# Value projection by four heads and layer norm 1 of the second batch placed between the head steps of attention

## The edit

- V is projected by groups of four heads (256 columns). Only the first group of the first batch stays in the lead-in; the groups after it, the Q and K of the next group and, in the first batch, layer norm 1 and the transposes of the second batch are cut into pieces by a table and laid into the first 37 slots of every 40. Two PSUM banks (4 and 5) take the jobs in turn.
- The second batch has no lead-in of its own: its normalised, transposed rows go to HBM (`xns`) during the first batch's head steps and come back into `xlnT` late in them.
- Layer norm 1's subtract and multiply, and the last multiply of layer norm 2, are on GpSimd. The copy of the transposed tiles out of PSUM is on ScalarE.
- The loads and stores of the residual in the output projection are of one 128 x 512 tile each, with a semaphore each, where they were of eight tiles.
- The first two blocks' rows for the feed-forward part and its first weights are loaded during the second batch's head steps; those of the third and fourth block are loaded a block earlier. At the turns between its layers TensorE waits for the last input tile only before the matmuls that read it.

```diff
+def projection_table():
+    bank_user = {4: ("a", 7), 5: ("b", 7)}
+    h, ktile = 0, TT
+    for b in range(BPC):
+        for g in range(4):
+            gn = b * 4 + g + 1
+            if gn >= NG:
+                continue
+            jobs = [(k, gn * 8 + j) for j in range(8) for k in "ab"] + [("v", gn * 8 + j) for j in range(8)]
+            if b == 0 and g < 2:
...             (a transpose job ("t", ktile) after every third)
+            total = 8 * len(jobs)
+            first = 4 if b == 1 and g == 0 else 0
+            width = NF - first
...             (8 pieces of each job spread evenly over the width slots)
@@ sync_prog
+                for K in ending(b, u, "t"):
+                    sy.wait_ge(xl_done, K + 1)
+                    sy.dma_start(out=xns[K - TT], in_=xst[K % 2][:, :]).then_inc(xst_st[K % 2], 16)
...
-            sy.dma_start(out=x1t[1], in_=xT[b, :, 512:1024].rearrange("(o p) n -> p o n", p=128)).then_inc(x1_in[1], 16)
+            for ot in range(8):
+                load_x1(b, 1, ot)
...
-            if nb >= 2:
-                sy.wait_ge(u_mm, 32 * (nb - 1))
-                sy.dma_start(out=xl2[nb % 2][:, :, :], in_=xls[b, :, nbo * 1024:(nbo + 1) * 1024]...
+            if nb == 1 or nb == 2:
+                b1, nbo1 = divmod(nb + 1, 2)
+                sy.wait_ge(u_mm, 32 * nb)
...
+                sy.dma_start(out=xl2[(nb + 1) % 2][:, :, :], in_=xls[b1, :, nbo1 * 1024:(nbo1 + 1) * 1024]...
@@ pool_prog
+        def norm1(K):
+            g.wait_ge(rs_done, K + 1)
...
+            g.tensor_scalar(out=xn[K % 2][:, :], in0=xt[xt_slot(K)][:, :], scalar1=mv[:, K % 4, 0:1],
+                            scalar2=rs[:, K % 4:K % 4 + 1], op0=ALU.subtract, op1=ALU.mult).then_inc(xn_done, 1)
...
+            for u in range(NU):
+                if b == 0:
+                    for K in before_t(u, 2):
+                        norm1(K)
...             (then the masks of slot u)
@@ pe_prog
+        def projections(b, u):
+            for kind, n, m0, m1 in PIECES.get(b * NU + u, []):
+                _, bank, prev = JOBS[(kind, n)]
+                if m0 == 0:
+                    bank_free(*prev)
+                if kind == "a":
+                    rope_half(n, n % 8, 0, bank, m0, m1)
+                elif kind == "b":
+                    rope_half(n, n % 8, 1, bank, m0, m1)
+                elif kind == "v":
+                    values(n, bank, m0, m1)
+                else:
+                    transposes(n, bank, m0, m1)
...
         for b in range(BPC):
             if b > 0:
                 t.wait_ge(x1_done, 32 * b)
-                t.wait_ge(xo_done, 32 * b - 8)
-            transposes(b * TT)
-            t.wait_ge(wv_in, 16 * (b + 1))
-            for k in range(TT):
...             (the values of all heads)
-            for r in range(8):
-                rope_mm(b, r, 0, 16)
...
+                    projections(b, u)
...
-                    if ot == 0:
-                        if li == 0:
-                            t.wait_ge(ga_done, 32 * (nb + 1))
+                    if li == 0 and ot == 0:
+                        t.wait_ge(ga_done, 32 * nb + 31)
...
+                        if ot == 0 and ic == 31:
+                            if li == 0:
+                                t.wait_ge(ga_done, 32 * nb + 32)
@@ act_prog
+                    for W in ending(b, u - 1, "v"):
...
+                        value_out(W, JOBS[("v", W)][1])
```

More of the change, by code:

```diff
@@ L55, with ending, before_t @@
 NSLOT = len(AV_UPTO)
[L58 to L62, removed]
+def projection_table():
+    bank_user = {4: ("a", 7), 5: ("b", 7)}
+    h, ktile = 0, TT
+    jobs_of, pieces = {}, {}
+    for b in range(BPC):
[5 more added lines that the diff above has]
+            if b == 0 and g < 2:
+                out = []
+                for i, job in enumerate(jobs):
+                    out.append(job)
+                    if i % 3 == 2:
+                        out.append(("t", ktile))
+                        ktile += 1
+                jobs = out
+            total = 8 * len(jobs)
+            first = 4 if b == 1 and g == 0 else 0
+            width = NF - first
+            base = b * NU + g * GSL + first
+            done = 0
+            for k, n in jobs:
+                bank = 4 + h % 2
+                m = 0
+                while m < 8:
+                    slot = done * width // total
+                    m1 = m
+                    while m1 < 8 and done * width // total == slot:
+                        m1 += 1
+                        done += 1
+                    pieces.setdefault(base + slot, []).append((k, n, m, m1))
+                    m = m1
+                jobs_of[(k, n)] = (base + slot, bank, bank_user[bank])
+                bank_user[bank] = (k, n)
+                h += 1
+    return jobs_of, pieces
+JOBS, PIECES = projection_table()
+ENDING = {}
+for _job, _row in JOBS.items():
+    ENDING.setdefault(_row[0], []).append(_job)
+def ending(b, u, kind):
+    return [n for k, n in ENDING.get(b * NU + u, []) if k == kind]
+def before_t(u, early):
+    return [K for K in range(TT, 2 * TT) if max(0, JOBS[("t", K)][0] - early) == u]
 def diag_before(s):
@@ L127, in build_program @@
     asb = lambda n_, sh_, dt: aes.enter_context(nc.sbuf_tensor(n_, sh_, dt))
-    xlnT = asb("xlnT", [128, 8, N], BF16)
-    wqk = [asb(f"wqk{i}", [128, 8, 256], BF16) for i in range(2)]
+    xlnT = asb("xlnT", [128, TT, 8, 128], BF16)
+    wqkv = [asb(f"wqkv{i}", [128, 8, 256], BF16) for i in range(3)]
     sca = contextlib.ExitStack()
@@ L147, in build_program @@
[L147 to L161, removed]
+    scb.enter_context(nc.sbuf_tensor("pr_lo", [128, 4 * 1024], BF16))
+    xlo1 = scb.enter_context(nc.sbuf_tensor("xlo1", [128, 8, 512], BF16))
+    xb = scb.enter_context(nc.sbuf_tensor("xb", [128, 4, 512], BF16))
@@ new lines, in build_program @@
+    sq = scb.enter_context(nc.sbuf_tensor("sq", [128, 4, 512], BF16))
+    m2 = scb.enter_context(nc.sbuf_tensor("m2", [128, 512], F32))
+    rst = scb.enter_context(nc.sbuf_tensor("rst", [128, 512], F32))
+    dtm = scb.enter_context(nc.sbuf_tensor("dtm", [128, 2, 512], F32))
+    scb.close()
+    scc = contextlib.ExitStack()
+    xt_hi = [scc.enter_context(nc.sbuf_tensor(f"xt{i}", [128, D], F32)) for i in (2, 3)]
+    scc.close()
+    asb("scratch", [128, RP * 1024 + 4 * 512 + 2048 + 1024], BF16)
@@ L162, in build_program @@
     cosv = asb("cosv", [128, N], F32)
     sinv = asb("sinv", [128, N], F32)
+    qk0 = asb("qk0", [128, 4, N], BF16)
+    wo = asb("wob", [128, 8, D], BF16)
+    scx = contextlib.ExitStack()
+    scx.enter_context(nc.sbuf_tensor("V_lo", [128, TT * 256], BF16))
+    xlo0 = scx.enter_context(nc.sbuf_tensor("xlo0", [128, 8, 512], BF16))
+    scx.close()
+    V = [asb(f"V{i}", [128, TT, 256], BF16) for i in range(2)]
+    att = asb("att", [128, 8, N], BF16)
+    scl = contextlib.ExitStack()
+    xt_lo = [scl.enter_context(nc.sbuf_tensor(f"xt{i}", [128, D], F32)) for i in (0, 1)]
@@ L164, in build_program @@
+    xn = [scl.enter_context(nc.sbuf_tensor(f"xn{i}", [128, D], BF16)) for i in range(2)]
+    xst = [scl.enter_context(nc.sbuf_tensor(f"xst{i}", [128, D], BF16)) for i in range(2)]
+    scl.close()
+    x1a = asb("x1a", [128, 8, 512], F32)
+    qk1 = asb("qk1", [128, 4, N], BF16)
     aes.close()
-    x1t = [qk[i][:, :, :].bitcast(F32).rearrange("p a (m n) -> p (a m) n", m=2) for i in range(2)]
+    xt = xt_lo + xt_hi
+    xlo = [xlo0, xlo1]
+    qk = [qk0, qk1]
+    x1t = [x1a[:, :, :], qk1[:, :, :].bitcast(F32).rearrange("p a (m n) -> p (a m) n", m=2)]
@@ L178, in build_program @@
     fes.close()
-    c_tab = sem("c_tab")
+    c_scl = sem("c_scl")
+    c_tab = [sem(f"c_tab{i}") for i in range(4)]
+    c_id = sem("c_id")
     c_msk = sem("c_msk")
     c_dve = sem("c_dve")
-    wv_in = sem("wv_in")
     wo_in = sem("wo_in")
@@ L186, in build_program @@
     wk_in = sem("wk_in")
-    xt_in = [sem(f"xt_in{i}") for i in range(2)]
+    wv_in = sem("wv_in")
+    xt_in = [sem(f"xt_in{i}") for i in range(4)]
     st_done = sem("st_done")
@@ L194, in build_program @@
     xl_done = sem("xl_done")
+    xst_st = [sem(f"xst_st{i}") for i in range(2)]
+    xln_in = [sem(f"xln_in{i}") for i in range(4)]
     v_mm = sem("v_mm")
@@ L208, in build_program @@
     nm_done = sem("nm_done")
-    x1_in = [sem(f"x1_in{i}") for i in range(2)]
+    x1_in = [[sem(f"x1_in{i}_{o}") for o in range(8)] for i in range(2)]
     o_mm = sem("o_mm")
@@ L219, in build_program @@
     xo_done = sem("xo_done")
-    x1_st = [sem(f"x1_st{i}") for i in range(2)]
+    x1_st = [[sem(f"x1_st{i}_{o}") for o in range(8)] for i in range(2)]
     xl_st = [sem(f"xl_st{i}") for i in range(2)]
@@ L239, in sync_prog, with load_x, spread @@
     def sync_prog(sy):
+        def load_x(K):
+            b, k = divmod(K, TT)
+            sy.dma_start(out=xt[xt_slot(K)][:, :], in_=xr[b, k * 128:(k + 1) * 128, :]).then_inc(xt_in[xt_slot(K)], 16)
+        def spread(G, g, pos):
+            j = pos
```

(203 more changed lines are left out.)

389 lines of the change are left out of this document (191 added, 198 removed).

## The computation

```python
x = x + attn(layernorm(x))          # causal, rotary embedding on Q and K, then Wo
h = layernorm(x)
h = silu(h @ w1.T * s1) * (h @ w2.T * s2)     # 1024 -> 4096
h = gelu(h @ h1.T * sh1)                      # 4096 -> 4096
h = gelu(h @ h2.T * sh2)                      # 4096 -> 4096
x = x + h @ w3.T * s3                         # 4096 -> 1024
```

## Where the time went without the edit

| what | value |
|---|---|
| time, median of 3 runs | 6691.47 us (6444.96 to 6923.78) |
| time of the profiled execution | 6455.16 us |
| its span, slowest of 8 cores (6428.5 to 6453.6) | 6453.6 us |
| PE (TensorE matmul) busy | 5914.8 us, 92% |
| ACT (ScalarE) busy | 1105.4 us, 17% |
| DVE (VectorE) busy | 898.9 us, 14% |
| POOL (GpSimd) busy | 470.3 us, 7% |
| chain of waits that ended last | PE 86%, DVE 4%, issue 3%, ACT 3%, DMA 2% |

### Profiler output for the unedited kernel

How to read it: one execution, slowest core, us unless ns; L and a number is a source line. 1 busy time by engine, 2 the same in 40 slices (tenths; PEclk the granted TensorE clock), 3 DMA queues, 4 the chain that set the end, 5 groups by cost and what they waited for, 6 DMA issues and landing times.

```text
span 6453.6 us, 67828 instructions; the slowest of 8 cores (6428.5 to 6453.6 us)
## 1 busy us (share of the span) xinstructions
PE 5914.8 (92%) x28257; PEld 2621.8 (41%) x28800; DVE 898.9 (14%) x1034; ACT 1105.4 (17%) x1281; POOL 470.3 (7%) x827
## 2 busy tenths in 40 slices
PE   5777568877999999999999999999999999999999
PEld 2223222233444444444444444444444444444444
DVE  3544444533100000010000001100000011000000
ACT  1456215552100000011000000100000011000000
POOL 0112001210100000010000000100000011000000
PEclk9888788988999999999999999999999999999999
DMA  4111421125544344554443445544444455444445
GB/s 100 39 25 42 137 67 24 27 73 133 78 78 79 72 79 77 113 86 77 79 78 73 79 76 130 77 77 78 76 75 79 93 113 81 74 78 76 74 79 111
DMA packets 150474, 510.03 MB, mean 79 GB/s; under 512 B 20384, under 2 KB 44960, under 8 KB 112544
## 3 DMA queue, kind: packets, MB, share of 16 engines
q0 software_dynamic: 81648, 386.01, 34.5%
q1 hardware_dynamic: 68528, 119.65, 5.7%
HBM read 832.84 MB, written 41.94 MB: 136 GB/s over the span
## 4 chain that ended last, share of the span: by engine, by line
PE 86%; DVE 4%; issue 3%; ACT 3%; DMA 2%; SPq 1%; DVEq 0%; ACTq 0%; another core or an unknown queue 0%
PE PS L571 55%; PE PS L550 14%; PE PS L584 7%; PE PS L405 2%; PE PS L430 2%; ACT pr L623 2%; PE PS L489 2%; PE PS L458 2%; PE PS L437 2%; DVE rec L721 1%; SPq L264 1%; PE PS L523 1%; DMA qk<-xT 1%; DMA xt<-xr 1%; DVE dtm L770 1%
## 5 line engine op out<-in xcount | busy, mean ns | idle before, releaser
L571 PE MATMUL PS<-hA,hwb 128*128 128x512 bf16 x8028 | 1760.1, 379 | 15.1 <-DVE hA L799 6.4
L571 PE MATMUL PS<-hB,hwb 128*128 128x512 bf16 x8028 | 1760.1, 379 | 14.5 <-ACT hB L671 5.8
L571 PEld LDWEIGHTS PS<-hA,hwb 128*128 128x128 bf16 x8192 | 801.3, 98 | 973.9 <-issue 8.3
L571 PEld LDWEIGHTS PS<-hB,hwb 128*128 128x128 bf16 x8192 | 801.3, 98 | 973.3 <-issue 7.7
L623 ACT ACTIVATE pr<-PS 128x1024 bf16<-128x1024 f32 (+3 forms) x640 | 533.6, 896 | 438.6 <-PE PS L489 436.9
L806 DVE SCALAR_TENSOR_TENSOR x1w<-PS,s3v,x1w 128x1024 f32<-128x1024 f32 x32 | 41.1, 1284 | 3957.5 <-PE PS L584 3957.5
L550 PE MATMUL PS<-xl,w1b 128*128 128x512 bf16 x2009 | 467.8, 383 | 54.5 <-DMA xl<-xls 50.7
L550 PE MATMUL PS<-xl,w2b 128*128 128x512 bf16 x2006 | 459.6, 379 | 2.2
L584 PE MATMUL PS<-hA,hwb 128*128 128x512 bf16 x2007 | 440.5, 379 | 8.3 <-ACT hA L671 6.1
L671 ACT ACTIVATE hA<-PS,sh2v 128x1024 bf16<-128x1024 f32 x128 | 142.6, 1114 | 1632.2 <-PE PS L571 1632.2
L671 ACT ACTIVATE hB<-PS,sh1v 128x1024 bf16<-128x1024 f32 x128 | 142.6, 1114 | 1569.6 <-PE PS L571 1569.6
(11 more groups left out here) (65 smaller groups left out, 1826.4 us busy)
## 6 DMA issues: line engine op xcount, KB each, us to landing
hwb<-h1w POOLq DMA_DIRECT2D x128, 1024.0 KB, 7.7
hwb<-h2w POOLq DMA_DIRECT2D x128, 1024.0 KB, 7.7
w1b<-w POOLq DMA_DIRECT2D x128, 256.0 KB, 3.8
w2b<-w POOLq DMA_DIRECT2D x128, 256.0 KB, 3.8
hwb<-w POOLq DMA_DIRECT2D x32, 1024.0 KB, 9.2
xt<-xr SPq DMA_DIRECT2D x32, 512.0 KB, 3.6
qk<-rr SPq DMA_DIRECT2D x512, 32.0 KB, 1.9
qk<-xT SPq DMA_DIRECT2D x8, 2048.0 KB, 10.4
```

Source lines behind the costliest of these rows:

```text
L571: ins = t.matmul(PS[:, bk + hf, :], hwb[K % 2][:, ic * 128:(ic + 1) * 128], src[:, ic * 1024 + hf * 512:ic * 1024 + hf * 512 + 512], start ...
```

## On the chip

Run time went down by 5.5%.

The changed kernel is faster. It took 6113.65 and 6116.57 us, the kernel before 6444.96 to 6462.53 us: the ratio on record is 0.9453, 95% interval 0.9366 to 0.9541 (the times printed here give 0.946 to 0.949). (In the other four of its six runs the cores of one or both dies were granted a lower clock, so the median of all six, 6769.35 us, says nothing of the change, and every time and row here, of either kernel, is from other runs, cores or stretches.) The profile after is from another execution of the same kernel, which took 6113.21 us with a span of 6111.7 us on its slowest core; there PE is busy 5886.5 us (96%), ACT 1135.4, DVE 812.8 and POOL 674.2.

What follows compares the result with a forecast made beforehand. TensorE was taken to wait in head-step gaps, lead-ins, output projections and for feed-forward rows. Minus 186, 82, 35, 46, 45, plus 50 and 15 gave minus 329, from 6454 to about 6125 us; predicted 6120, range 6020 to 6320.

Steps and rivals of the forecast that it cites:

- the six stages: Lead-in -82 us, first head steps +50, first output projection with second lead-in -221, second head steps +15, second output projection -46, feed-forward -45.
- The second lead-in goes: Between the batches: minus 186 us; its 106 us of TensorE work lands in the first head steps, plus 50.
- The second head steps take three quarters of a value projection: Second batch's head steps: about 45 us of added work, mostly absorbed by 97 us of gaps, plus 15.
- The term that was mis-sized: First head steps: about 458 us of TensorE work, filled to nine tenths, takes about 500 us, plus 50.
- The first lead-in at 110 us: Start of kernel: GpSimd norms at 2.7 us a tile, 43 us for sixteen, fit into 110 us; minus 82.
- The output projections at 85 and 90 us: After each batch's head steps: no longer waiting for eight tiles at a time, minus 35 and minus 46 us.
- 45 us of row loads off the feed-forward part: Feed-forward part: TensorE's idle 50.7 us for rows is nearly all prefetched away, minus 45 us.
- The strongest way to the other side: Two banks and GpSimd norms before masks stall 320 slots by 1.2 us, 380 us: about 6500 us; slower by over 2%: 0.02.

## Afterwards

### Why the prediction was right

The kernel took 6113.65 us where 6120 us were forecast. The main cause of the measured 342 us is that TensorE no longer stands half idle in two lead-ins and two output projections: the first lead-in fell from 191.7 to 107.1 us, first output projection and second lead-in together from 306.9 to 72.1, the second output projection from 137.1 to 71.9, and the head steps that took the work in grew by only 65.5 and 10.2 us. Three parts were priced by runs. With the second batch's lead-in taken out from between the head steps again the changed kernel took some 32 us more; with the output projections' transfers of eight tiles put back, 34 to 37 us more; and ScalarE's order of work in the lead-in, changed in the kernel before with two more row buffers, took some 100 us off it. They need not add up. What is left (values moved off the lead-ins, norms on GpSimd, earlier loads) no run took apart.

That the time came within 7 us of the forecast is in part luck: the six stages missed their terms by -2.6, +15.5, -13.8, -4.8, -19.2 and +12.0 us, which nearly cancel.

- *The second lead-in goes, minus 186 us, for plus 50 in the first head steps.* Right in sum, but the prediction gave the whole to the placement between head steps. With the second lead-in put back in sequence, in its new form, the kernel took 6142.17 and 6149.53 us: the placement alone is worth some 32 us. The larger part is the new form of the lead-in, which in sequence cost 116.1 us. In the old lead-ins TensorE waited 74.6 and 74.4 us for VectorE's norms. The old one ran at 6.90 us a tile in a loop: ScalarE took a tile's reciprocal root only after it had copied out an earlier tile's values, and norm, transposes and the next value matmuls waited for it. Taking the root first, with four row buffers, brought the old kernel's period to 4.73 us and its time to 6348.57 us, some 100 us less, with all values still in the lead-ins; four row buffers alone left it at 6.90 us.
- *The second head steps take three quarters of a value projection, about 45 us, into their gaps, plus 15.* Right in size: the second head steps grew by 10.2 us. With the second lead-in put back in sequence both head steps, with the values in them, took 447 us, where the kernel before took 448 and 449 without, though TensorE's busy time in them was 29 and 30 us more (about 1% of the matmuls are missing from the trace before). The gaps were not the ones that the prediction named, short waits for exponentials: in the first head steps of the kernel before TensorE waited 39 us for exponentials and 56 us for VectorE's rotations of Q and K, most of it for the PSUM bank that they free. The first head steps by their four groups of heads, before and then after (length, then busy time of PE, PEld, DVE, ACT and POOL, granted clock, share of the DMA engines, GB/s):

```profile
191.70:304.90 113.20, 93.16 (x585) 32.86 (x594) 55.12 (x64) 66.22 (x80) 22.37 (x34) 0.89 0.14 32
304.90:424.60 119.70, 95.43 (x615) 34.02 (x624) 58.55 (x64) 69.00 (x83) 23.45 (x36) 0.91 0.13 28
424.60:542.10 117.50, 93.48 (x598) 33.40 (x606) 58.56 (x64) 66.34 (x80) 21.30 (x34) 0.88 0.12 27
542.10:639.80 97.70, 70.20 (x486) 28.39 (x486) 36.45 (x18) 65.22 (x79) 20.72 (x32) 0.83 0.13 44
```

```profile
107.10:241.00 133.90, 109.49 (x787) 48.99 (x786) 67.20 (x88) 81.39 (x113) 54.51 (x45) 0.94 0.43 103
241.00:380.80 139.80, 113.13 (x804) 50.32 (x802) 70.43 (x85) 81.76 (x113) 53.79 (x43) 0.93 0.25 65
380.80:500.90 120.10, 105.90 (x738) 44.74 (x736) 58.53 (x64) 70.63 (x89) 22.92 (x35) 0.94 0.25 64
500.90:620.70 119.80, 105.89 (x754) 45.26 (x752) 58.53 (x64) 71.34 (x89) 22.92 (x35) 0.96 0.23 53
```

The third group held pieces of Q and K before, and holds pieces of Q, K and V after, with no norms: TensorE's busy time rises from 93.5 to 105.9 us, its granted clock from 0.88 to 0.94, and the group takes 120.1 us against 117.5. The added matmuls went into the gaps. TensorE's waits in that group, before and then after (who waited for whom: us in total, times, longest; u is a product of VectorE's rotations, pr an exponential), show which:

```profile
PE PS L405 <- DVE u L704: 16.3, 4, 5.1
PE PS L489 <- ACT pr L623: 5.0, 13, 0.5
```

```profile
PE PS L569 <- DVE u L933: 5.0, 3, 2.0
PE PS L569 <- DVE u L939: 2.5, 2, 1.8
PE PS L579 <- DVE u L939: 1.4, 1, 1.4
PE PS L689 <- ACT pr L840: 5.1, 11, 1.0
```

The waits for rotations fell from 16.3 to 8.9 us, those for exponentials stayed at 5. That the values, laid between the pieces of Q and K in the two banks, gave the rotations their time, and that the higher clock helped to pay for the added matmuls, is argued from these rows; no run took either apart.

- *The term that was mis-sized* is the price of the second lead-in in the first head steps: 65.5 us, where head steps that TensorE fills to nine tenths were forecast, plus 50. The forecast was 458 us of TensorE work at nine tenths, which is 509 us and plus 61; the prediction wrote about 500 and plus 50, a slip of some 10 us. Measured, TensorE is busy 434.4 of 513.6 us, 85%: less work than forecast, and less densely packed. With the second lead-in put back in sequence the stage came back to 447.0 us, 66.6 less, so the whole price is that lead-in's and the first batch's own values cost nothing there. The rows of the four groups give the parts: 20.7 and 20.1 us in the first two groups, which also carry the norms and transposes, 2.6 in the third, and 22.1 in the last, which had nothing to fill it before (97.7 us at clock 0.83) and now takes 119.8.
- *The first lead-in at 110 us, with norms of 2.7 us a tile on GpSimd, 43 us for sixteen.* Right in time, with two flaws: a tile took 3.78 us on GpSimd, sixteen 60.8, which still fitted into the 107.1 us, though TensorE waited 29.1 us there for them; and the prediction did not see the loop through ScalarE's order. In the kernel before, four row buffers and the root taken first brought the first lead-in from 195.1 to 156.3 us (core 0 of each trace) with all its work kept.
- *The output projections at 85 and 90 us, and 45 us of row loads off the feed-forward part.* The output projections were to gain by no longer waiting for eight tiles at a time. They took 72.1 and 71.9 us, and the feed-forward part gained 33.0. One error lies in both: of the 50.7 us of waits for rows, 27.3 lay in the second output projection's stretch. The fine transfers carry 45 us of the two stages: with transfers of eight tiles put back they took 94.8 and 94.3 us, with two waits of VectorE for loads, 11.4 and 11.0 us, in the first. What else shortened them was not taken apart.
- *The strongest way to the other side*, that two PSUM banks and GpSimd's norms ahead of the masks stall every slot by 1.2 us, did not come: a slot of the first head steps went from 2.80 to 3.21 us, one of the second from 2.81 to 2.87 (stretches over 160 slots).

### What to carry to other kernels

Before work is moved off a stage that stands half idle, follow its chain of waits around one period: here an in-order engine took a small step of the next tile behind a wait for the last one, and moving one line (with two more buffers) took 100 us off the old kernel, where the large rearrangement took 342. More buffers did nothing here while another wait in the loop ended later (6441 us against 6451 to 6459). Filling a stage's gaps with matmuls can be nearly free where TensorE waits there for other engines (some 29 us more of TensorE work, and head steps no longer), but the stretch that had no pieces laid into it before paid 22 us for its first filling, and the groups with norms, copies and transposes paid 20 us each. Ask the trace which engine a gap waits for: here it was VectorE's rotations more than the exponentials.

### What the runs showed of the hardware that was not expected

GpSimd's subtract and multiply of a 128 x 1024 float32 tile into bf16 takes 4.7 times as long as VectorE's (the three numbers after the count are the shortest, median and longest in ns, the next two the first and last start in us; after, then before):

```profile
L447 POOL TENSOR_SCALAR xn<-xt,mv,rs x32: 3768/3778/4161, 8.7 to 365.5; 128x1024 bf16<-128x1024 f32 x32
```

```profile
L691 DVE TENSOR_SCALAR xn<-xt,mv,rs x32: 792/812/815, 28.6 to 893.9; 128x1024 bf16<-128x1024 f32 x32
```

The Trainium skill, "GPSIMD Engine Reference", section "Engine selection", says of elementwise operations on a tile, for which it advises VectorE, that one with a single input runs at roughly line rate on GpSimd; the trace does not agree for this one, 3.78 against 0.81 us.

Transfers of 256 KB with a semaphore each served the output projection better than transfers of 2 MB: 72.1 us against 94.8. (The 234 GB/s of that stretch against 159 is a mean over a shorter stretch, not the speed of a transfer.) The Trainium skill, "DMA: Bandwidth & Descriptors", section "Bandwidth", has the rule to batch transfers to 1 MiB or more; where a consumer waits for a whole transfer, these runs go the other way.
